# Retention layer with a gated feed-forward: transposes by DMA in place of TensorE

**Profiler page.** The page is one execution under the profiler, slowest core; times in us unless marked ns, Lnnn a source line. Parts: engine busy times, 40 slices in busy tenths (PEclk is TensorE's granted clock), DMA queues, the critical chain, the costliest instruction groups (busy, mean ns, idle before and its releaser), DMA issues.

```text
span 2147.2 us, 30636 instructions; the slowest of 8 cores (2140.9 to 2147.2 us)
## 1 busy us (share of the span) xinstructions
PE 2092.5 (97%) x10576; PEld 982.7 (46%) x10576; DVE 698.7 (33%) x1158; ACT 609.9 (28%) x1153; POOL 359.6 (17%) x996
## 2 busy tenths in 40 slices
PE   5789999999999999999999999999999999999998
PEld 2344444444444444444444444444444444444443
DVE  3644444443132231232234444444421211111211
ACT  3454454442111111111124444444410110110110
POOL 1234344443200000000103232323300000000000
PEclk9999999999999999999999999999999999999999
DMA  8336566669635425435513141413583352351422
GB/s 195 80 66 96 83 99 115 117 108 205 197 98 159 155 89 169 155 105 159 129 59 65 30 73 35 81 45 70 127 226 99 99 187 78 118 167 69 141 88 76
DMA packets 96200, 242.20 MB, mean 113 GB/s; under 512 B 10928, under 2 KB 28464, under 8 KB 96048
## 3 DMA queue, kind: packets, MB, share of 16 engines
q1 hardware_dynamic: 66096, 185.70, 27.2%
q0 software_dynamic: 29952, 54.54, 17.6%
HBM read 261.17 MB, written 46.14 MB: 143 GB/s over the span
## 4 chain that ended last, share of the span: by engine, by line
PE 94%; DMA 2%; DVE 2%; issue 1%; ACT 1%; POOL 0%; SPq 0%; DVEq 0%; ACTq 0%; POOLq 0%
PE R L362 59%; PE U L725 15%; PE OA L744 10%; PE OA L514 2%; PE U L484 2%; PE X L556 1%; PE OA L509 1%; DMA wgu<-wgu_bf 1%; DMA wqA<-wq 1%; DMA xa<-x 1%; PE R L449 1%; PE X L466 1%; PE X L341 0%; ACT xnT L349 0%; DVE st L290 0%
## 5 line engine op out<-in xcount | busy, mean ns | idle before, releaser
L362 PE MATMUL R<-xnT,wgu 128*128 128x512 bf16 x3072 | 668.8, 379 | 1.5 <-DMA wgu<-wgu_bf 1.1
L362 PEld LDWEIGHTS R<-xnT,wgu 128*128 128x128 bf16 x3072 | 299.6, 98 | 360.4 <-issue 2.6
L725 PE MATMUL U<-wd_sb,hT 128*128 128x512 bf16 x1536 | 336.7, 379 | 0.0
L697 DVE TENSOR_TENSOR hT<-sg,R 128x512 bf16<-128x512 bf16 x192 | 131.6, 687 | 499.3 <-PE R L362 498.1
L688 ACT ACTIVATE sg<-R 128x512 bf16<-128x512 f32 x192 | 114.7, 597 | 531.5 <-PE R L362 528.3
L725 PEld LDWEIGHTS U<-wd_sb,hT 128*128 128x128 bf16 x1536 | 149.9, 98 | 179.4
L744 PE MATMUL OA<-wo_sb,ogl 128*128 128x512 bf16 x1024 | 226.2, 379 | 0.0
L494 DVE SCALAR_TENSOR_TENSOR S<-S,U 128x1024 bf16<-128x1024 bf16 x112 | 136.7, 1220 | 245.5 <-PE U L484 245.2
L752 DVE TENSOR_TENSOR g<-g,OA 128x1024 f32<-128x1024 f32 x32 | 39.1, 1221 | 434.8 <-PE OA L744 434.8
L744 PEld LDWEIGHTS OA<-wo_sb,ogl 128*128 128x128 bf16 x1024 | 100.3, 98 | 120.8
L736 ACT ACTIVATE g<-U 128x1024 f32<-128x1024 f32 x32 | 32.8, 1024 | 427.1 <-PE U L725 427.1
(11 more groups left out here) (90 smaller groups left out, 1933.4 us busy)
## 6 DMA issues: line engine op xcount, KB each, us to landing
wgu<-wgu_bf SPq DMA_DIRECT2D x192, 512.0 KB, 4.0
og_sp<-ogst SPq DMA_DIRECT2D x128, 128.0 KB, 1.9
ogl<-og_sp SPq DMA_DIRECT2D x32, 512.0 KB, 5.8
ox<-x SPq DMA_DIRECT2D x32, 512.0 KB, 5.2
out<-ox SPq DMA_DIRECT2D x32, 512.0 KB, 2.9
wd_sb<-fdw POOLq DMA_DIRECT2D x48, 256.0 KB, 6.8
xa<-x SPq DMA_DIRECT2D x16, 512.0 KB, 8.4
xl<-x SPq DMA_DIRECT2D x16, 512.0 KB, 3.9
```

Of the source, the lines that this page charges most:

```text
L362: ins = e.matmul(ring[r][:, :], l, m, start=(k == 0), stop=(k == KC - 1))
L697: t_ev = DVE.do(lambda e: e.tensor_mul(out=hT[:, m * 512:(m + 1) * 512], in0=sg[:, g0:g0 + 512], in1=ring[r][:, :]), sDVE)
L725: ins = e.matmul(U[:, n * 512:(n + 1) * 512], hT[:, k * 512 + tt * 128:k * 512 + (tt + 1) * 128], wd_sb[:, k * D + n * 512:k * D + (n + 1) ...
```

**Starting point.**

| | before |
|---|---|
| median of 3 runs | 2148.02 us (2147.86 to 2405.06) |
| the profiled execution: its time, its span | 2148.79 us, 2147.2 us |
| spans of the 8 cores | 2140.9 to 2147.2 us |
| TensorE (PE) busy | 2092.5 us, 97% |
| VectorE (DVE) busy | 698.7 us, 33% |
| ScalarE (ACT) busy | 609.9 us, 28% |
| GpSimd (POOL) busy | 359.6 us, 17% |
| SyncE's DMA queue (q1) | 185.70 MB, 27.2% of 16 engines' span |
| GpSimd's DMA queue (q0) | 54.54 MB, 17.6% |
| granted TensorE clock, mean | 0.997 |

**Reference program.**

```python
xn = layernorm(x)                                   # x: 16 x 2048 x 1024, float32
q, k = rotary(xn @ Wq), rotary(xn @ Wk)             # 4 heads of 256
v = xn @ Wv                                         # 4 heads of 512
# retention, in chunks; gamma is a constant of the head
attn  = (q @ k.T) * D                               # D[i, j] = gamma^(i-j) for i >= j
o     = attn @ v + (q * cross_q) @ S
S     = gamma^chunk * S + (k * cross_k).T @ v
s = (rmsnorm(o) * silu(xn @ Wg)) @ Wo
g = silu((silu(xn @ w_gate.T) * (xn @ w_up.T)) @ w_down.T)   # int weights / 127
return x + s * g
```

**Modification.** LayerNorm tiles 4 to 15 of the first sequence and all 16 of the second are transposed by one SBUF to SBUF DMA each (256 KB), in place of eight TensorE transposes and a ScalarE copy; tiles 0 to 3 stay on TensorE, in a bank of the ring. k is transposed once for a block of four chunks by such a DMA (256 KB), right after its rotary step. Gated outputs are stored as they are, and the reload of 512 KB per tile transposes. The bank X becomes a fourth bank of the ring; `og` has four buffers; in the first two blocks, state updates come one to two slots later.

```diff
-    ring = [nc.alloc_psum_tensor(f"R{i}", [128, 512], F32) for i in range(3)]
+    ring = [nc.alloc_psum_tensor(f"R{i}", [128, 512], F32) for i in range(4)]
-    X = nc.alloc_psum_tensor("X", [128, 1024], BF16)
...
+    def dma_t(sem, out, in_):
+        return SP.do(lambda e: e.dma_start_transpose(out=out, in_=in_), sem, 16)
...
-    def ln_trans(s, t, t_norm):
+    def ln_trans_pe(t, t_norm):
         b = t % 2
-        PE.wait(t_const[0], t_norm, free["X"])
+        r = ring_i[0] % 4
+        ring_i[0] += 1
+        X = ring[r][:, :].bitcast(BF16)
+        PE.wait(t_const[0], t_norm, ring_free[r])
...
+    def ln_trans(s, t, t_norm, t_room=None):
+        b = t % 2
+        SP.wait(t_norm, t_room)
+        dst = xnT[:, :].rearrange("p (k t) -> p k t", k=KC)[:, :, t * 128:(t + 1) * 128]
+        xn_tok[(s, t)] = xn_free[b] = dma_t(S[f"xt{t % 4}"], dst, xn[:, b * D:(b + 1) * D])
...
+        if which == 1:                                   # end of rope
+            SP.wait(rope_last[0], kt_free[sl], ox_free[0])
+            kt_tok[(s, bi)] = dma_t(S[f"kt{sl}"], ktok[:, sl * 1024:(sl + 1) * 1024].rearrange("p (c t) -> p c t", c=8),
+                                    dst[:, :])
...
-            PE.wait(t_const[0], free["X"])               # end of at_kt, now scores
-            def kt(e):
-                for d in range(2):
-                    o = d * 512 + cc * 128
-                    ins = e.transpose(X[:, d * 128:(d + 1) * 128], kT[:, o:o + 128], idm_sb[:, 0:128])
-                return ins
-            t_kt = PE.do(kt, sPE)
-            ACT.wait(t_kt, self.u.get(i - 2), g2_free[0])
-            b = (i % 2) * 256
-            self.kt[i] = ACT.do(lambda e: e.copy(out=ktok[:, b:b + 256], in_=X[:, 0:256]), sACT)
...
-            PE.wait(self.kt[i], v_tok[(self.s, bi, cc)], free["U"])
+            b = sl * 1024 + cc * 128
+            PE.wait(kt_tok[(self.s, bi)], v_tok[(self.s, bi, cc)], free["U"])
...
-    def og_t(self, i):
-            PE.wait(self.og[i], free["X"])
-            def tr(e):
-                for j in range(4):
-                    ins = e.transpose(X[:, j * 128:(j + 1) * 128], og[:, b + j * 128:b + (j + 1) * 128],
-                                      idm_sb[:, 0:128])
-                return ins
-            self.ogt[i] = PE.do(tr, sPE)
-            ACT.wait(self.ogt[i], self.store[q])
-            t_ev = ACT.do(lambda e: e.copy(out=ogst[:, q * 512:(q + 1) * 512], in_=X[:, 0:512]), sACT)
+            SP.wait(self.og[i])                          # end of gate
+            self.store[i % 4] = dma(SP, S[f"ogs{i % 4}"], og_sp[self.s * NCH + c, :, h * 512:(h + 1) * 512],
+                                    og[:, b:b + 512])
...
-                elif u == 2:                             # slot, first two blocks
-                    self.upd(i)
-                    self.at_kt(i + 1)
-                elif u == 3:
-                    self.out(i - 1)
-                    if i >= 2:
-                        self.og_t(i - 2)
-                    self.upd(i)
+                elif u == 2:
+                    self.scores(i + 1)
+                elif u == 3:
+                    self.upd(i - 1)
+                    self.out(i - 1)
+                elif u == 4:
+                    self.scores(i + 1)
+                    self.gate(i - 1)
+                elif u == 5:
+                    self.upd(i)
+                    self.out(i)
...
-        ogl_tok[q] = dma(SP, S[f"ogl{q}"], ogl[:, q * 2048:(q + 1) * 2048], og_sp[s * NCH + t, :, :])
+        ogl_tok[q] = dma_t(S[f"ogl{q}"], ogl[:, q * 2048:(q + 1) * 2048].rearrange("p (c t) -> p c t", c=16),
+                           og_sp[s * NCH + t, :, :])
...
-                    if pend:                             # after each tile_out of the first sequence
-                        ln_trans(s + 1, *pend.pop())
-                    pend.append((t, ln_norm(s + 1, t)))
+                    ln_trans(s + 1, t, ln_norm(s + 1, t), gu_last)
```

More of the change, by code:

```diff
@@ L166, in build_nc @@
     ropeB = at("ropeB", 1024, BF16, z2 + 2048)
[L167 to L170, removed]
+    og = at("og", 4 * 512, BF16, z2 + 4096)
     z3 = take(4096)
-    ogst = at("ogst", 4 * 512, BF16, z3)
+    ktok = at("ktok", 2 * 1024, BF16, z3)
     ox = [at("ox0", D, F32, z3), at("ox1", D, F32, z2), at("ox2", D, F32, z2 + 4096)]
@@ L176, in build_nc @@
     atm = at("atm", 2 * 128, BF16, z4)
-    ktok = at("ktok", 2 * 256, BF16, z4 + 512)
-    dump = at("dump", 512, BF16, z4 + 1536)
+    dump = at("dump", 512, BF16, z4 + 512)
+    st0 = at("st0", 4 * 12, F32, z4 + 1536)
+    mv0 = at("mv0", 4 * 2, F32, z4 + 1536 + 256)
+    nl0 = at("nl0", 20, F32, z4 + 1536 + 320)
     sg = new("sg", 3 * 512, BF16)
@@ L199, in dma @@
         return lane.do(lambda e: e.dma_start(out=out, in_=in_), sem, 16)
-    ring_free = [None] * 3
+    def dma_t(sem, out, in_):
+        return SP.do(lambda e: e.dma_start_transpose(out=out, in_=in_), sem, 16)
+    ring_free = [None] * 4
     ring_i = [0]
-    free = {"X": None, "U": None, ("O", 0): None, ("O", 1): None}
+    free = {"U": None, ("O", 0): None, ("O", 1): None}
     g2_free = [None]
@@ L207, in build_nc @@
     w_use = [None] * 3
-    xn_tok, xn_tile = {}, {}
+    xn_tok = {}
     xl_tok, xl_free = [None] * 2, [None] * 2
@@ L213, in build_nc @@
     rope_last = [None]
+    ox_tok, ox_free = [None] * 3, [None] * 3
+    kt_tok, kt_free = {}, [None] * 2
     eraw_free = [None] * 2
@@ L347, in ln_trans @@
         dst = xnT[:, :].rearrange("p (k t) -> p k t", k=KC)[:, :, t * 128:(t + 1) * 128]
[L348 to L351, removed]
+        src = X.rearrange("p (k t) -> p k t", k=KC)
+        ring_free[r] = ACT.do(lambda e: e.copy(out=dst, in_=src), sACT)
+        xn_tok[(0, t)] = ring_free[r]
+    def ln_trans(s, t, t_norm, t_room=None):
[3 more added lines that the diff above has]
+        xn_tok[(s, t)] = xn_free[b] = dma_t(S[f"xt{t % 4}"], dst, xn[:, b * D:(b + 1) * D])
     def group(mm, *toks):
-        r = ring_i[0] % 3
+        r = ring_i[0] % 4
         ring_i[0] += 1
@@ L371, in g_qk @@
                                   xnT[:, k * T + n * 512:k * T + (n + 1) * 512]),
-                       w_tok[(s, h, which)], xn_tok[(s, n)])
+                       w_tok[(s, h, which)], *(xn_tok[(s, 4 * n + u)] for u in range(4)))
         e0 = which * 1024 + d * 512
@@ L403, in g_vg @@
         r, tok = group(lambda k: (xnT[:, k * T + t0:k * T + t0 + 128], w[:, k * 512:(k + 1) * 512]),
-                       w_tok[(s, h, which)], xn_tile[(s, 4 * n + cc)])
+                       w_tok[(s, h, which)], xn_tok[(s, 4 * n + cc)])
         dst = BL[sl][which][:, cc * 512:(cc + 1) * 512]
@@ L428, in __init__ @@
             self.s = s
-            self.m, self.kt, self.u, self.o, self.st, self.sq, self.og, self.ogt, self.r = (
-                {} for _ in range(9))
-            self.store = [ox_free[0]] * 4
+            self.m, self.u, self.o, self.st, self.sq, self.og, self.r = ({} for _ in range(7))
+            self.store = [None] * 4
             self.og_room = ox_free[2]
@@ L437, in where, with scores @@
             return h, c, bi, c % 4, bi % 2
-        def at_kt(self, i):
+        def scores(self, i):
             h, c, bi, cc, sl = self.where(i)
             qT, kT = BL[sl][0], BL[sl][1]
-            r = ring_i[0] % 3
+            r = ring_i[0] % 4
             ring_i[0] += 1
@@ L452, in at_kt @@
             t_at = PE.do(sc, sPE)
-            DVE.wait(t_const[0], t_at, self.o.get(i - 2))
+            DVE.wait(t_const[0], t_at, self.o.get(i - 2), g2_free[0])
             a = (i % 2) * 128
@@ L458, in at_kt @@
             ring_free[r] = self.m[i]
-            if c == 15:
-                return
-            PE.wait(t_const[0], free["X"])
-            def kt(e):
-                for d in range(2):
-                    o = d * 512 + cc * 128
-                    ins = e.transpose(X[:, d * 128:(d + 1) * 128], kT[:, o:o + 128], idm_sb[:, 0:128])
-                return ins
-            t_kt = PE.do(kt, sPE)
-            ACT.wait(t_kt, self.u.get(i - 2), g2_free[0])
-            b = (i % 2) * 256
-            self.kt[i] = ACT.do(lambda e: e.copy(out=ktok[:, b:b + 256], in_=X[:, 0:256]), sACT)
-            free["X"] = self.kt[i]
         def upd(self, i):
@@ L478, in upd @@
             vt = BL[sl][2]
-            b = (i % 2) * 256
-            PE.wait(self.kt[i], v_tok[(self.s, bi, cc)], free["U"])
+            b = sl * 1024 + cc * 128
+            PE.wait(kt_tok[(self.s, bi)], v_tok[(self.s, bi, cc)], free["U"])
             def um(e):
                 for d in range(2):
-                    ins = e.matmul(U[:, d * 512:(d + 1) * 512], ktok[:, b + d * 128:b + (d + 1) * 128],
+                    ins = e.matmul(U[:, d * 512:(d + 1) * 512], ktok[:, b + d * 512:b + d * 512 + 128],
                                    vt[:, cc * 512:(cc + 1) * 512], start=True, stop=True)
@@ L487, in upd @@
             self.u[i] = PE.do(um, sPE)
+            if cc == 3 or c == 14:
```

(66 more changed lines are left out.)

**Estimate beforehand.** The prediction took TensorE to bound the kernel nearly everywhere, idle only in the first 120 us. From 2148 us it took 53 for transposes and 5 for bank stalls, and added 6 for transfers: 2096 us, range 2070 to 2145.

**Effect.** New time over old: 0.9753, so faster.

The kernel took 2095.26 us (median of 4 runs, 2092.30 to 2097.71), against 2148.39 us for the kernel before in the same comparison: a ratio of 0.9753, 95% interval 0.974 to 0.9765. That is 53.1 us less.

A forecast was written before the change was run, and what follows sets the result against it.

The forecast's parts named there:

- TensorE bounds the kernel after the start, so time taken off it comes off the end: After the first 120 us: TensorE is busy all 220 us from 240 to 460 us, so savings count one for one.
- A transpose costs 55 ns, the distance to the next start, and not its duration: TensorE's transposes: four of a gated output take 0.22 us to the next matmul, eight of a LayerNorm tile 0.44 us.
- 53 us off for the removed transposes: On TensorE: 128 groups of four (28 us), 120 pairs for k (13 us), 28 LayerNorm tiles of eight (12 us).
- 5 us off for stalls of the shared bank, by a fourth ring bank: Near the start: short stalls on the shared transpose bank, 0.3 us before one tile, go with a fourth bank; 5 us.
- 6 us more for transfers at the start: At the start: LayerNorm tiles go out shortly before use, loads there took 8.4 us to land; 6 us added.
- The other way, to 2155 us: Reloads of 20 us or more back up SyncE's queue; TensorE waits in feed-forward and at the start; no separate chance.

**Why the prediction came out right, and which of its terms did not.**

The main cause is TensorE's own time in the 976 transposes. TensorE bounds the kernel (97% busy before and after, in steady state 220.0 of 220 us), and each transpose holds it for about 55 ns, the distance from one start to the next. With as many transposes of a constant put back on TensorE, which nothing waits for, while the DMA still did the work, the kernel after with a ring of three PSUM banks in place of four rose from 2098.3 to 2139.8 us: 41.5 of the 53.1 us that the change gained. Of the other 11.6 us, 3.0 us are the distance between the times with three and with four ring banks (2098.3 and 2095.3 us). The last 8.6 us are not TensorE's work, which is equal in the two kernels compared; they are in the main waiting, net of the new waits at the start. With only the gated outputs moved to the DMA, 5.3 us of waits for the shared bank went; that the rest is due to this bank and its evictions too is argued and not shown.

- **TensorE bounds the kernel after the start, so time taken off it comes off the end.** Right: from the first gate and up group (where the feed-forward of the first sequence starts) to the end, the 528 constant transposes put there cost 28.1 us where 29.0 us were counted.
- **A transpose costs 55 ns, the distance to the next start, and not its duration.** Right. The busy times of the three groups in the kernel before, 49.4 us for the gated outputs, 33.1 for k and 20.6 for LayerNorm, would have promised about 100 us, since each group's last 0.16 us or so overlap the next matmul. Moving the gated outputs alone to the DMA brought 33.6 us: 28.2 us at 55 ns each and 5.3 us of waits.
- **53 us off for the removed transposes.** Mis-sized: 41.5 us by the run that put them back. The step that failed is that all 976 were priced as if TensorE had no idle time; of the 448 before the first gate and up group, counted at 24.6 us, 14.0 us showed on the slowest core. Of the 10.6 us between, 6.6 us were idle time that they filled (46.7 us without them, 40.1 with them, on the slowest cores in the first 240 us), and 4 us came back through a higher granted clock (0.93 against 0.81 from 56 to 120 us). The shortfall lies with k and LayerNorm: the gated outputs came off in full when they alone were moved, while k and the LayerNorm tiles, counted at 25.5 us, brought 19.6 us on top, and this with the fourth bank.
- **5 us off for stalls of the shared bank, by a fourth ring bank.** The stalls were real, but the bank is not what ended them. With gated outputs alone moved to the DMA, and three ring banks kept, the kernel gained 33.6 us, 5 us beyond the 28 us of its transposes, which is what their waits behind LayerNorm evictions had come to (5.3 us before). The fourth bank is worth 4.0 us elsewhere: with three, TensorE waits 3.5 us in the feed-forward stage for VectorE to release a bank. The kernel before did not wait there with its three, so this is a wait of the change's own, and no gain over the kernel before.
- **6 us more for transfers at the start.** The cost is there: in the first 130 us the slowest core's TensorE waits 5.3 us for LayerNorm transfers, 4.9 us for one of k and 4.1 us for VectorE held up by a LayerNorm transfer. Much of that stands in place of the old waits for the shared bank: in the first 240 us it is idle for 49.0 us, 45.4 us before. The prediction had named the late landing alone, and not that a slow transfer keeps its source buffer and so stops VectorE. With the first sequence's LayerNorm tiles back on TensorE the kernel took 2091.7 us, 3.5 us less, which its interval does not resolve.
- **The other way, to 2155 us: transposing transfers at a few times a plain one's duration.** It did not come: a reload of 512 KB landed in 5.1 us against 5.8 us before, and TensorE never waits for one.

So 2096 us against 2095.3 us measured rests partly on terms that cancel: the 53 us were some 12 us too many, and the two smaller terms, together 1 us against the gain, turned out to be 11.6 us for it. That they cancel to 0.7 us is luck; the mechanism and the price of a transpose were right.

**What to carry to other kernels.**

Price a short instruction on the bounding engine by the distance from its start to the next one's start, not by its duration or its group's busy time. Then ask for each copy whether the engine would have been idle there: those in a full stretch count whole, and of those beside waits a part can turn into waiting. When an engine's read is replaced by a transfer, look at who rewrites the source, since the buffer now stays taken until the transfer has landed, and whatever stands behind that writer in its engine's order waits too.

**What the runs showed that was not expected.**

- A transposing DMA holds SyncE far longer than a plain one: 1.22 us at the median for 256 KB and 2.98 us for 512 KB, against 0.38 us for a plain reload of 512 KB. In the steady state nothing on TensorE waits for it. At the start it counts: on the slowest core the chain of work that ended last runs through an issue of 3.35 us at 115.27 us, behind which the next transfer stood.
- A transfer of a LayerNorm tile lands in 3.1 us at the median but up to 12.2 us, and this at the start, where the 16 DMA engines are 0.68 busy from 56 to 120 us (0.31 before) and 0.81 from 100 to 140 us (0.30 before).
- Some waits are followed by slow matmuls. In the kernel after, TensorE takes 3.62 us for sixteen matmuls, stands still for 2.46 us behind a LayerNorm transfer, and then takes 3.35 us for eight, which else take 1.89 us:

```profile
48.59 3.62 PE L375 MATMUL R<-xnT,wkA 128*128 128x512 bf16 x16
54.67 3.35 PE L375 MATMUL R<-wvA,xnT 128*128 128x512 bf16 x8 [2.46 <-DMA xnT<-xn]
```

```profile
54.50:58.00 3.50, 3.33 (x8) 1.02 (x8) 2.38 (x11) 0.75 (x1) 0.00 (x0) 0.55 0.09 20
```

The mean granted clock from 54.5 to 58 us is 0.55 (the number behind the busy times), so mostly 1.2 and not 2.4 GHz. That wait's price is 2.46 us and 1.46 us more. Not every wait has it: after 3.09 us of standing still, at 96.81 us, the next eight take 1.89 us.
